# A four-layer graph network: the second node stage divided over two loops, and carries placed by one product a tile

## The chip, the cores and the metric

One NeuronCore of a Trainium2 chip runs the kernel. The metric is device time in microseconds (us) of one execution, and the number given is the median of several. PE is TensorE (PEld its loading of weights), DVE is VectorE, ACT ScalarE, POOL GpSimd; SP is the engine that issues most of the transfers (SPq its queue).

## The reference

The graph has N = 100000 nodes with 96 features and E = 25000 edges, sorted by their target `dst`. Four layers follow one another, each of the form x = x + layer(relu(layernorm(x))). The change lies in the third layer and behind the fourth:

- Layer 3 makes node_feat = BN(relu(h W_node + b)) for all nodes, BN being a normalization over all nodes. For every edge it makes a message BN(relu([h[src], h[dst], edge_feat] W_msg + b)), sums the messages of each target, and adds both sums to x.
- Layer 4 is attention: per edge a score for each of 8 heads, the exponent of it, a sum of weighted values and of weights for each target, and their quotient, added to x.

BN over the nodes needs the statistics of all nodes before any node_feat is final, and BN over the messages needs those of all messages.

## The kernel before

Edges come in 200 tiles of 125, four tiles to a group, so 50 groups (`GR`), which is the number of steps of an edge loop. Nodes come in blocks of 1024 (`BLK`), 128 partitions by 8, so 98 blocks (`NB`), the last one smaller. The program is a sequence of blocks that end in a barrier of all engines. Inside one, every engine has a program of its own; `pipeline(eng, items, depth, step)` runs `step` once for each group (written out for the first eight and the last ones, a loop of four between), and semaphores order the engines. `ready` waits until item n is done, `free` until the buffer is free again (a ring of R = 4 or of 2), `landed` until a transfer has arrived, `left` until the store out of a buffer has arrived. Each engine works through its list in order, so whatever stands in front of an instruction holds it up. SP's list holds the waits as well as the transfers.

The stages around the change, in order:

1. The node stage (from L1159) makes x2 and relu(h W_node + b), which goes to `f_table` as 96 features by 1024 nodes for each block. It gathers BN statistics.
2. The second message stage (from L1532) makes the message of every edge, reduces each tile with a product against the matrix of equal targets `S`, and leaves the sums in `U` (`edge_rows`), 97 numbers an edge. Beside it runs **the second node stage**: `blocks(at)` (L1564) gives two node blocks to each of 49 steps. For each, SP loads `FT` (L1595) and `XN` (L1598), ACT applies the BN affine (`affine_of`, L1622), PE turns eight pieces of 96 x 128 (`turn_rows`, L1672) into one bank `pO`, DVE adds them onto the rows of x2 in two halves (`add_rows`, L1746), and SP stores the result to `out` (L1590, in the step two behind, ahead of the loads). SP's step is: row of targets (L1582), edge attributes (L1585), stores of the blocks two steps back, loads of this step's blocks, and a store of kept rows `keep_rows` (L1603, four steps back).
3. `carry_block` (L841): a run of equal targets can go on from one tile into the next. The sums at the tiles' ends (`tails`) and beginnings (`heads`) are loaded, multiplied by `joins`, and give `carry` and `back.carry`: what each tile has to add to its first, or last, target. After this the BN of the messages is folded (L1797).
4. The carries' stage (from L1810, names with l2b). For each group `Totals.pick_first` (L912) makes on DVE, for `first_row` and `last_row` and for two halves of the tiles, the rows that belong to one tile, by a multiplication with the mask `tile_sel` (L917). `Totals.place` (L921) multiplies them with the carries on PE, four products for each tile, 100 rows of weights each (L929). `Totals.add` (L933) adds the result to `U`; DVE applies the BN affine, adds the kept rows `KP` and writes the final rows of the edges' targets back into `U` (L1870). SP loads `KP` (L1824) and stores the rows (L1829); POOL scatters those of each target's last edge to `out` (L1841), which overwrites rows that the second node stage has stored.
5. The attention's message stage (from L1874), its `carry_block`, and its carries' stage (from L2034, names with l3b), the last one. That has one side only (`first_row`), so two products a tile. POOL scatters 96 features an edge to `out` (`send`, L945).

`place` is, without its waits:

```
for u in range(GT):
    for i, (_, what) in enumerate(self.sides):
        for h in range(2):
            last = pe.matmul(self.pcar[k][:, u * self.w:(u + 1) * self.w], self.pick[k][:, 2 * i + h, u, :], what[:, h, 0:self.w],
                             start=(i == 0 and h == 0), stop=(2 * i + h == parts - 1))
```

Of the kernel before, what the change touches and what calls it, by code (L numbers as in the profile page):

```python
# [8 lines left out]
ALU = mybir.AluOpType  # L9
ACT = mybir.ActivationFunctionType  # L10

D = 96
EP = 125
# [120 lines left out]
def build(nc, A, out):  # L134
# [12 lines left out]
    HB = HI // 2  # L147
    IW = max(HI, NP)
    assert E == ET * EP and ET % (2 * GT) == 0 and NB % 2 == 0 and TAILP * TAILG == N - FULL * BLK
    assert HB <= 512 and TC <= 128  # L150
# [9 lines left out]
    keep_rows = internal("keep_rows", E)  # L160

    ctx = ExitStack()
    with ctx:
# [35 lines left out]
        tile_sel = sb("tile_sel", [TC, 2, ET])  # L199
# [126 lines left out]
        with ExitStack() as c:  # L326
# [106 lines left out]
            with nc.Block() as block:  # L433
# [42 lines left out]
                def _(pool):  # L476
                    pool.memset(dnext_row[:, :, :], -1).then_inc(s_fill, 1)
                    pool.memset(ident[:, :], 0.0).then_inc(s_fill, 1)
                    pool.memset(tile_sel[:, :, :], 0.0).then_inc(s_fill, 1)
                    pool.memset(earlier[:, :, :], 1.0).then_inc(s_fill, 1)  # L480
                    for k in range(R):
# [16 lines left out]
                    pool.wait_ge(s_fill, 4 + R)  # L498
# [3 lines left out]
                    pool.affine_select(out=tile_sel[:, :, :], in_=tile_sel[:, :, :], compare_op=ALU.not_equal, fill=1.0,  # L502
                                       base=0, pattern=[[TC, 2], [-1, ET]], channel_multiplier=1).then_inc(s_const, 1)
# [87 lines left out]
                def _(pe):  # L591
# [23 lines left out]
                    pe.wait_ge(s_const, 12)  # L615
# [45 lines left out]
                def _(v):  # L661
# [13 lines left out]
                    v.wait_ge(s_const, 12)  # L675
# [158 lines left out]
                    me.done(v.tensor_scalar(need_blocks[:, 0, :], need_blocks[:, 1, :], 1.0, None, ALU.add))  # L834
                    v.wait_ge(s_w, NW)
# [5 lines left out]
        def carry_block(U, width, tag, back=None):  # L841

            with ExitStack() as c:
# [3 lines left out]
                s_t, s_c, s_e = sem(f"{tag}_tails_loaded"), sem(f"{tag}_carried"), sem(f"{tag}_carry_ready")  # L847
                s_hd, s_jt, s_jc, s_bk = sem(f"{tag}_heads_loaded"), sem(f"{tag}_joins_turned"), sem(f"{tag}_joins_kept"), sem(f"{tag}_carried_back")
                with nc.Block() as block:
                    @block.sync  # L850
                    def _(sp):
                        for h in range(2):
                            sp.dma_start(tails[:, h, 0:width], U[EP - 1:EP, h * TC:(h + 1) * TC, 0:width]).then_inc(s_t, 16)
                        if back:
                            for h in range(2):
                                sp.dma_start(back.heads[:, h, 0:width], U[0:1, h * TC:(h + 1) * TC, 0:width]).then_inc(s_hd, 16)
                            sp.wait_ge(s_hd, 32)
                        sp.wait_ge(s_t, 32)

# [41 lines left out]
        class Totals:  # L901
# [3 lines left out]
            def __init__(self, tag, c, width, back=None):  # L905
                self.w = width
                self.sides = [(first_row, carry)] + ([(last_row, back.carry)] if back else [])
                self.pick = [sb(f"{tag}_pick{k}", [TC, 2 * len(self.sides), GT, EP], c=c) for k in range(2)]
                self.pcar = [pb(f"{tag}_pcar{k}", [EP, 512], c) for k in range(2)]
                self.s_pick, self.s_car, self.s_used = sem(f"{tag}_picked"), sem(f"{tag}_carries_placed"), sem(f"{tag}_carries_used")  # L910

            def pick_first(self, v, at):  # L912
                free(v, self.s_car, at, 2)
                shape = [TC, GT, EP]
                for i, (rows, _) in enumerate(self.sides):
                    for h in range(2):
                        last = v.tensor_tensor(self.pick[at.pair()][:, 2 * i + h, :, :], rows[:, h:h + 1, :].to_broadcast(shape),  # L917
                                               tile_sel[:, h, bass.ds(GT * at.n, GT)].rearrange("p (u a) -> p u a", a=1).to_broadcast(shape), ALU.mult)
                last.then_inc(self.s_pick, 1)

            def place(self, pe, at):  # L921
                k = at.pair()
                ready(pe, self.s_pick, at)
                free(pe, self.s_used, at, 2)
                parts = 2 * len(self.sides)
                for u in range(GT):
                    for i, (_, what) in enumerate(self.sides):
                        for h in range(2):
# [1183 lines left out]
```

## Time and profile before

| | |
|---|---|
| median of 3 runs | 3949.3 us (3939.67 to 3961.84) |
| profiled execution | 3961.03 us, span 3959.3 us |
| busy: PE, DVE, POOL, ACT | 79%, 76%, 61%, 40% of the span |
| DMA in the mean | 138 GB/s |
| mean granted TensorE clock | 0.779 of full |

Busy shares over the whole span mix stages with different limits, so a stage is read by itself: its length from the first and last start of a line, its step from their distance, and its limit from what ends the waits in it. A clock of 1.00 is 2.4 GHz, one of 0.50 is 1.2 GHz. The DMA share is the mean over the core's 16 DMA engines. In the queue of SP an issue normally takes some 0.3 us; one that takes longer stands for a place in the hardware's queue.

### The profile page before, as it was taken

Reading aid. Unit: us, or ns where it says so; the run is one execution under the profiler, and the core shown is the slowest. Engines: PE = TensorE matmul, PEld = TensorE weight load, DVE = VectorE, ACT = ScalarE, POOL = GpSimd, SP = SyncE. Lnnn points to the kernel's source line nnn. Section 1 sums busy time; section 2 is a strip of 40 time slices with the busy share of each in tenths; the row PEclk is TensorE's granted clock in tenths of the full one; section 3 lists DMA queues with packets and bytes.
Section 4 is the critical chain, followed back from the end, with each engine's and each line's share of the span. In section 5 each row is a group of like instructions: output and inputs, shape, how many; then the busy total and the mean of one; then the engine's idle time right before and its main releaser. Section 6 shows DMA issues by size and latency. Waiting matters only on the chain. (4 is left out here: it accounts for less than half of the span.)

```text
span 3959.3 us, 72294 instructions
## 1 busy us (share of the span) xinstructions
PE 3140.8 (79%) x18155; PEld 2478.0 (63%) x18155; DVE 2997.5 (76%) x11055; ACT 1595.7 (40%) x3321; POOL 2401.9 (61%) x1828
## 2 busy tenths in 40 slices
PE   6668788875997888888885889888899778887554
PEld 1357677663665666656553566566799767777553
DVE  8868888865885999999985676667577578886554
ACT  0012222223443888888873444444000056663000
POOL 3588877877886777753234333332377765553887
PEclk9978888876777999999996777777555578886555
DMA  9546565573333777776656877777233232221221
GB/s 323 151 103 121 115 125 115 115 79 70 78 78 81 217 222 222 225 213 204 206 169 163 218 225 224 220 224 214 64 83 82 70 87 74 75 73 36 58 59 45
DMA packets 588161, 547.10 MB, mean 138 GB/s; under 512 B 431720, under 2 KB 477558, under 8 KB 587251
## 3 DMA queue, kind: packets, MB, share of 16 engines
q1 hardware_dynamic: 377425, 383.32, 35.4%
q0 software_dynamic: 185600, 85.32, 13.0%
q10 hardware_dynamic: 24994, 77.00, 5.5%
q14 instruction: 105, 0.86, 0.1%
q8 instruction: 37, 0.61, 0.1%
HBM read 334.92 MB, written 249.89 MB: 148 GB/s over the span
## 5 line engine op out<-in xcount | busy, mean ns | idle before, releaser
L1502 POOL DMA_INDIRECT l_x<-x_table,l_idx x200 | 246.6, 1233 | 421.9 <-issue 390.7
L531 POOL DMA_INDIRECT x_table<-l_tot,l_to x200 | 404.6, 2023 | 108.3 <-issue 55.8
L1261 POOL DMA_INDIRECT edge_rows<-x_table,dst_i x200 | 242.3, 1211 | 284.9 <-SPq L1233 200.2
L626 PEld LDWEIGHTS l_plook<-deg_h,l_hot 128*125 128x125 f16 x3200 | 313.7, 151 | 87.9 <-issue 87.5
L1841 POOL DMA_INDIRECT out_dram<-edge_rows,end_i x200 | 264.4, 1322 | 151.5 <-issue 141.3
L1502 POOL DMA_INDIRECT l_x<-out_dram,l_idx x200 | 245.7, 1229 | 181.5 <-issue 173.8
L626 PE MATMUL l_plook<-deg_h,l_hot 128*125 128x196 f16 x3200 | 322.9, 268 | 37.9 <-DVE l_sq L751 25.2
L513 POOL DMA_INDIRECT l_x<-in_x_dram,dst_i x200 | 249.5, 1248 | 139.0 <-DMA l_x<-in_x_dram,dst_i 74.9
L945 POOL DMA_INDIRECT out_dram<-l3b_o,l3b_idx x200 | 251.5, 1257 | 116.7 <-DVE l3b_o L2081 61.5
L1337 PE MATMUL n_pt<-ident,n_c 128*96 128x128 f32 x1566 | 209.8, 278 | 126.5 <-ACT n_c L1315 122.3
L1315 ACT ACTIVATE n_c<-n_x,n_shift,n_rstd 128x96 f32<-128x96 f32 (+1 forms) x783 | 290.2, 458 | 10.8 <-DVEq L1412 10.8
L1010 POOL DMA_INDIRECT l_x<-x_table,l_idx x200 | 250.4, 1252 | 69.4 <-issue 51.0
L1248 POOL DMA_INDIRECT agg_table<-edge_rows,end_i x200 | 238.1, 1191 | 78.7 <-issue 75.0
L287 ACT ACTIVATE l_w<-l_w,eps_col 125x8 f32<-125x8 f32 (+1 forms) x150 | 44.1, 294 | 566.5 <-DVE l_w L272 566.3
L929 PE MATMUL l3b_pcar<-carry,l3b_pick 100*125 100x104 f32 x800 | 183.2, 423 | 110.8 <-DVE l3b_pick L917 110.8
L1337 PEld LDWEIGHTS n_pt<-ident,n_c 128*96 128x96 f32 x1566 | 171.1, 129 | 152.7 <-ACT n_c L1315 97.7
L638 PE MATMUL l_ptot<-l_msg,l_same 125*125 125x96 f32 x1000 | 162.0, 334 | 120.2 <-ACT l_msg L584 120.2
L929 PEld LDWEIGHTS l3b_pcar<-carry,l3b_pick 100*125 100x125 f32 x800 | 171.6, 329 | 122.4 <-DVE l3b_pick L917 97.7
L1362 PEld LDWEIGHTS n_pz<-WsT,n_h 97*128 97x128 f32 x1566 | 209.9, 195 | 54.0 <-issue 3.7
L638 PEld LDWEIGHTS l_ptot<-l_msg,l_same 125*125 125x125 f32 x1000 | 153.0, 245 | 128.1 <-ACT l_msg L584 82.8
L1622 ACT ACTIVATE n_fa<-n_ft,node_ac 96x1024 f32<-96x1024 f32 x98 | 121.3, 1238 | 237.3 <-DMA n_ft<-f_table 124.0
L1272 ACT ACTIVATE n_h<-n_pt 96x512 f32<-96x512 f32 (+1 forms) x392 | 208.7, 584 | 19.3 <-PE n_pt L1337 18.5
(290 smaller groups left out, 8635.4 us busy)
## 6 DMA issues: line engine op xcount, KB each, us to landing
n_x<-x_table SPq DMA_DIRECT2D x194, 384.0 KB, 3.2
x_table<-in_x_dram SPq DMA_DIRECT2D x16, 2343.8 KB
n_ag<-agg_table SPq DMA_DIRECT2D x97, 384.0 KB, 4.6
x_table<-n_x SPq DMA_DIRECT2D x97, 384.0 KB
f_table<-n_f ACTq DMA_DIRECT2D x97, 384.0 KB, 4.0
n_ft<-f_table SPq DMA_DIRECT2D x97, 384.0 KB
out_dram<-n_x SPq DMA_DIRECT2D x97, 384.0 KB
agg_table<-zeros ACTq DMA_DIRECT2D x48, 768.0 KB
```

The costliest lines, as they stand in the source:

```text
L513: pool.indirect_dma_start(X[:, t, :], None, A["x"], bass.IndirectOffsetOnAxis(ap=dst_i[:, t:t + 1], axis=0)).then_inc(s_gat[g % R], 16)
L531: pool.indirect_dma_start(x1, bass.IndirectOffsetOnAxis(ap=to[g % R][:, u:u + 1], axis=0), TOT[g % R][:, u, :], None, compute_op=ALU.add). ...
L626: last = pe.matmul(plook[0:EP, u, k * LH:(k + 1) * LH], H[:, k, j, u * EP:(u + 1) * EP], deg_h[:, s, j, :], start=(j == 0 and s == 0), sto ...
L638: last = pe.matmul(ptot[k][:, i * D:(i + 1) * D], S[k][:, tri(j) + i * EP:tri(j) + (i + 1) * EP], MSG[k][:, j, :], start=(j == i), stop=(j ...
L929: last = pe.matmul(self.pcar[k][:, u * self.w:(u + 1) * self.w], self.pick[k][:, 2 * i + h, u, :], what[:, h, 0:self.w], start=(i == 0 and ...
L945: pool.indirect_dma_start(table, bass.IndirectOffsetOnAxis(ap=idx[at.slot][:, u:u + 1], axis=0), rows[at.slot][:, u, :], None, bounds_chec ...
L1010: pool.indirect_dma_start(X[at.slot][:, u, :], None, x1, bass.IndirectOffsetOnAxis(ap=idx[at.slot][:, u:u + 1], axis=0)).then_inc(s_gat[at ...
L1261: pool.indirect_dma_start(U[:, t, 0:D], None, x2, bass.IndirectOffsetOnAxis(ap=dst_i[:, t:t + 1], axis=0)).then_inc(s_xd, 16)
L1315: last = act.activation(C1[T][0:P, g, :], X[o.slot][0:P, g, :], ACT.Relu, bias=shift[T][0:P, g:g + 1], scale=norm[T].rstd[0:P, g:g + 1])
L1337: last = pe.transpose(p[:, g // 4, (g % 4) * P:(g % 4 + 1) * P], C[at.pair()][0:P, g, :], ident[0:P, 0:P])
L1502: pool.indirect_dma_start(X[at.slot][:, u, :], None, table, bass.IndirectOffsetOnAxis(ap=idx[at.slot][:, u:u + 1], axis=0)).then_inc(s_gat ...
L1841: pool.indirect_dma_start(out, bass.IndirectOffsetOnAxis(ap=end_i[:, t:t + 1], axis=0), U[:, t, 0:D], None, bounds_check=top, oob_is_err=F ...
```

## The change

The second node stage is divided. Its first 48 blocks (`HN`) stay in the second message stage, one a step. The other 50 move into the carries' stage, one a step, with buffers, a bank for each half, and semaphores of their own. POOL's scatter of a group there waits until the blocks that its rows lie in have been stored (`need_blocks[:, 1]`, `s_blocks`).

The carries are placed by one product a tile. `carry_block` stores `first_row` and `last_row` as two rows in DRAM (`side_table`), and the carries as rows of a second table. For each group SP loads the two rows (one in the last stage) of sides and of carries onto two partitions, and the product has two (one) rows of weights. The mask `tile_sel` and the multiplications by it go. `load_kept` is written out at its one use.

```
+    HN = GR // R * R
+    side_table = internal("side_table", 2, E)
+    carry_table = [internal(f"carry_table{k}", 2, ET * (D + HEADS)) for k in range(2)]
-        tile_sel = sb("tile_sel", [TC, 2, ET])
...
+                    me.done(v.tensor_scalar(need_blocks[:, 1, :], need_blocks[:, 0, :], float(HN), 1.0, ALU.subtract, ALU.max))
...
+                            by_tile_of = side_table.rearrange("w (h t e) -> t w h e", h=2, e=EP)
+                            for k, rows in enumerate((first_row, last_row)):
+                                sp.dma_start(by_tile_of[:, k], rows[:, :, :]).then_inc(s_sd, 16)
                             sp.wait_ge(s_hd, 32)
+                            sp.wait_ge(s_sd, 32)
                         sp.wait_ge(s_t, 32)
+                        sp.wait_ge(s_e, 1)
+                        sp.dma_start(rows_of[:, 0], carry[:, :, 0:width]).then_inc(s_put, 16)
+                        if back:
+                            sp.wait_ge(s_e, 2)
+                            sp.dma_start(rows_of[:, 1], back.carry[:, :, 0:width]).then_inc(s_put, 16)
+                        sp.wait_ge(s_put, 32 if back else 16)
...
-            def pick_first(self, v, at):
+            def load(self, sp, at):
+                free(sp, self.s_car, at, R)
+                sp_seen(sp)
+                sp.dma_start(self.side[at.slot][0:self.n, :], side_table[0:self.n, bass.ds(GE * at.n, GE)]).then_inc(self.s_side[at.slot], 16)
+                sp.dma_start(self.car[at.slot][0:self.n, :], self.table[0:self.n, bass.ds(GT * self.w * at.n, GT * self.w)]).then_inc(self.s_row[at.slot], 16)
             def place(self, pe, at):
-                ready(pe, self.s_pick, at)
+                landed(pe, self.s_side, at)
+                landed(pe, self.s_row, at)
...
                 for u in range(GT):
+                    last = pe.matmul(self.pcar[k][:, u * self.w:(u + 1) * self.w], self.side[at.slot][0:self.n, u * EP:(u + 1) * EP],
+                                     self.car[at.slot][0:self.n, u * self.w:(u + 1) * self.w], start=True, stop=True)
...
             def blocks(at):
-                pair = [At(2 * at.turn + (2 * at.slot + i) // R, (2 * at.slot + i) % R) for i in range(2)]
-                return [b for b in pair if is_item(b, NB)]
+                return [at] if is_item(at, HN) else []
...
+                        if is_block(at):
...
+                            free(sp, s_fa, at, R)
+                            sp_seen(sp)
+                            sp.dma_start(FT[at.slot][:, 0:G, 0:P], f_block(b, P, G)).then_inc(s_ft[at.slot], 16)
+                            left(sp, s_on, at)
+                            sp_seen(sp)
+                            sp.dma_start(XN[at.slot][0:P, 0:G, :].rearrange("p g f -> p (g f)"), one_block(x2, b)).then_inc(s_xn[at.slot], 16)
                         if is_item(at, GR):
+                            tot.load(sp, at)
                             ...
+                        o = at.back(2)
+                        if is_block(o):
...
+                            sp.wait_ge(s_o, 2 * o.n + 2)
+                            sp_seen(sp)
+                            sp.dma_start(one_block(out, b), XN[o.slot][0:P, 0:G, :].rearrange("p g f -> p (g f)")).then_inc(s_on[o.slot], 16)
+                        o = at.back(3)
+                        if is_block(o):
+                            landed(sp, s_on, o)
+                            sp_seen(sp)
+                            sp.sem_inc(s_blocks, 1)
...
+                        blocks_kept = pool.value_load(need_blocks[0:1, 1, t:t + 1], min_val=1, max_val=NB - HN)
+                        pool.wait_ge(s_blocks, blocks_kept)
+                        seen(pool)
...
                         if is_item(at, GR):
                             tot.place(pe, at)
+                        for h in range(2):
+                            turn_rows(at.back(1), h)
...
-                        if is_item(at, GR):
-                            tot.pick_first(v, at)
+                        for h in range(2):
+                            add_rows(at.back(1), h)
                         o = at.back(1)
                         ...
```

ACT gets a program in the carries' stage that applies the affine to one block a step. In the last stage SP's step becomes `tot.load` and the load of `KP`, and DVE's `pick_first` goes.

## Rows read from the trace of the kernel before

**Rows 1.** Windows: busy us by engine, PEclk, DMA share, GB/s; steady stretches of three stages.
```profile
2145.00:2695.00 550.00, 482.03 (x2287) 328.82 (x2286) 377.64 (x1104) 249.03 (x367) 201.78 (x164) 0.75 0.79 223
2852.00:3131.00 279.00, 279.00 (x1331) 279.00 (x1331) 210.51 (x459) 0.00 (x0) 217.33 (x163) 0.50 0.36 83
3209.00:3578.00 369.00, 301.15 (x2216) 285.84 (x2214) 315.37 (x1065) 243.38 (x341) 210.48 (x172) 0.87 0.28 73
```

**Rows 2.** Timeline of SP's queue (start us, length us): the first transfers of stages.
```profile
2103.73 0.33 SPq L1582 DMA_DIRECT2D l_row<-in_dst_dram  x1
...
2787.24 1.77 SPq L853 DMA_DIRECT2D tails<-edge_rows  x2
...
2802.63 3.22 SPq L1824 DMA_DIRECT2D l2b_keep<-keep_rows  x3
...
3161.65 0.28 SPq L1903 DMA_DIRECT2D l_row<-in_dst_dram  x1
```

**Rows 3.** One line's instructions: duration min/median/max ns, first and last start us.
```profile
L1773 DVE SCALAR_TENSOR_TENSOR l_base<-l_pf,affine x50: 543/547/558, 2141.9 to 2779.6; 125x384 f32<-125x384 f32 x50
...
L1870 DVE TENSOR_TENSOR edge_rows<-l2b_keep,l2b_w x50: 557/557/559, 2814.4 to 3143.7; 125x384 f32 x40, 125x384 f32<-125x384 f32 x10
```

**Rows 4.** DMA issues: count and KB each.
```profile
n_ft<-f_table SPq DMA_DIRECT2D x97, 384.0 KB
...
l2b_keep<-keep_rows SPq DMA_DIRECT2D x50, 187.5 KB
```

**Rows 5.** Short windows, columns as in rows 1: last, message (two) and carries' stage.
```profile
3636.00:3645.50 9.50, 9.21 (x44) 8.96 (x44) 6.69 (x16) 0.00 (x0) 2.64 (x3) 0.50 0.38 97
2506.50:2509.50 3.00, 2.18 (x21) 2.02 (x21) 1.91 (x5) 2.09 (x3) 0.00 (x0) 1.00 0.37 106
...
2510.00:2512.50 2.50, 0.59 (x4) 0.27 (x4) 1.10 (x3) 1.00 (x1) 2.11 (x2) 1.00 1.07 323
2902.50:2908.50 6.00, 6.00 (x30) 6.00 (x30) 4.35 (x10) 0.00 (x0) 5.05 (x4) 0.50 0.39 91
```

**Rows 6.** Timeline of SP's queue in the second message stage.
```profile
2506.99 2.91 SPq L1590 DMA_DIRECT2D out_dram<-n_x  x2
...
2517.05 3.05 SPq L1585 DMA_DIRECT2D l_e<-in_edge_attr_dram  x1
```

**Rows 7.** Timeline of SP's queue in the first message stage, three pairs apart.
```profile
923.19 1.14 SPq L994 DMA_DIRECT2D l_row<-in_dst_dram  x1
...
933.29 0.41 SPq L994 DMA_DIRECT2D l_row<-in_dst_dram  x1
```

**Rows 8.** Windows of 13 us in the second message stage, columns as in rows 1.
```profile
2444.00:2457.00 13.00, 13.00 (x40) 7.95 (x40) 7.55 (x19) 5.27 (x8) 2.72 (x3) 0.50 0.68 194
2626.00:2639.00 13.00, 11.24 (x67) 6.91 (x65) 9.58 (x30) 7.08 (x11) 4.84 (x4) 1.00 0.87 241
```

**Rows 9.** Groups by line: busy us, mean ns of one | idle us before, releasers.
```profile
L945 POOL DMA_INDIRECT out_dram<-l3b_o,l3b_idx x200 | 251.5, 1257 | 116.7 <-DVE l3b_o L2081 61.5 <-issue 54.8 <-DMA out_dram<-l3b_o,l3b_idx 0.3
...
L929 PE MATMUL l2b_pcar<-carry,l2b_pick 100*125 100x97 f32 x800 | 209.1, 416 | 3.9 <-DVE l2b_pick L917 3.9
...
L1746 DVE TENSOR_TENSOR n_x<-n_po,n_x 128x384 f32<-128x384 f32 x196 | 107.4, 548 | 29.2 <-PE n_po L1672 21.9 <-DVE l_c L1520 6.8
...
L917 DVE TENSOR_TENSOR l2b_pick<-first_row,tile_sel 100x500 f32<-100x500 f32 x100 | 63.3, 673 | 1.6 <-PEq L184 1.0
```

**Rows 10.** Waits of DVE, 2145 to 2695: us in total, times, longest.
```profile
DVE l_same L319 <- DMA l_row<-in_dst_dram: 71.2, 35, 3.2
DVE l_rstd L292 <- ACT l_w L287: 57.7, 41, 3.1
```

**Rows 11.** Timeline of PE at half clock in the second message stage.
```profile
2491.60 0.85 PE L1672 MATMUL n_po<-ident,n_fa 96*128 96x96 f32 x4
```

**Rows 12.** Timeline of PE and ACT in the second layer's carry block.
```profile
2792.31 1.65 PE L870 MATMUL l_pc<-tails,joins 100*100 100x97 f32 x8 [4.52 <-DMA tails<-edge_rows]
...
2795.77 0.33 ACT L891 ACTIVATE l_carry_back<-l_pback 100x194 f32<-100x194 f32 x1 [1.43 <-PE l_pback L878]
```

More of the change, by code:

```diff
@@ L147, in build @@
     HB = HI // 2
+    HN = GR // R * R
     IW = max(HI, NP)
     assert E == ET * EP and ET % (2 * GT) == 0 and NB % 2 == 0 and TAILP * TAILG == N - FULL * BLK
+    assert GR >= HN >= NB - GR and HN < NB
     assert HB <= 512 and TC <= 128
@@ L614, in _ @@
                     pe.wait_ge(s_w, NWE)
-                    pe.wait_ge(s_const, 12)
+                    pe.wait_ge(s_const, 11)
                     def step(at):
@@ L905, in __init__ @@
             def __init__(self, tag, c, width, back=None):
-                self.w = width
-                self.sides = [(first_row, carry)] + ([(last_row, back.carry)] if back else [])
-                self.pick = [sb(f"{tag}_pick{k}", [TC, 2 * len(self.sides), GT, EP], c=c) for k in range(2)]
+                self.w, self.n, self.table = width, 2 if back else 1, carry_table[0 if back else 1]
+                self.side = [sb(f"{tag}_side{k}", [2, GE], c=c) for k in range(R)]
+                self.car = [sb(f"{tag}_car{k}", [2, GT * width], c=c) for k in range(R)]
@@ L909, in __init__ @@
                 self.pcar = [pb(f"{tag}_pcar{k}", [EP, 512], c) for k in range(2)]
-                self.s_pick, self.s_car, self.s_used = sem(f"{tag}_picked"), sem(f"{tag}_carries_placed"), sem(f"{tag}_carries_used")
-            def pick_first(self, v, at):
[L913 to L919, printed above, removed]
+                self.s_side, self.s_row = ring_sems(f"{tag}_sides_loaded"), ring_sems(f"{tag}_carries_loaded")
@@ L921, in place @@
             def place(self, pe, at):
                 k = at.pair()
-                ready(pe, self.s_pick, at)
+                landed(pe, self.s_side, at)
+                landed(pe, self.s_row, at)
                 free(pe, self.s_used, at, 2)
-                parts = 2 * len(self.sides)
                 for u in range(GT):
-                    for i, (_, what) in enumerate(self.sides):
-                        for h in range(2):
-                            last = pe.matmul(self.pcar[k][:, u * self.w:(u + 1) * self.w], self.pick[k][:, 2 * i + h, u, :], what[:, h, 0:self.w],
-                                             start=(i == 0 and h == 0), stop=(2 * i + h == parts - 1))
+                    last = pe.matmul(self.pcar[k][:, u * self.w:(u + 1) * self.w], self.side[at.slot][0:self.n, u * EP:(u + 1) * EP],
+                                     self.car[at.slot][0:self.n, u * self.w:(u + 1) * self.w], start=True, stop=True)
@@ L1843, in _, with step, turn_rows @@
                     pool.wait_ge(s_put, 16 * ET)
+                @block.scalar
+                def _(act):
+                    def step(at):
+                        if is_block(at):
+                            P, G = shape(node_block(at))
+                            landed(act, s_ft, at)
+                            if not (at.fixed and at.n < 2):
+                                act.wait_ge(s_ot, 2 * at.n - 2)
+                            act.activation(FA[at.pair()][:, 0:G, 0:P], FT[at.slot][:, 0:G, 0:P], ACT.Identity,
+                                           bias=node_ac[:, 1:2], scale=node_ac[:, 0:1]).then_inc(s_fa, 1)
+                    pipeline(act, NB - HN, 0, step)
                 @block.tensor
                 def _(pe):
+                    def turn_rows(at, h):
+                        if is_block(at):
+                            P, G = shape(node_block(at))
+                            g0, n = halves(G)[h]
+                            ready(pe, s_fa, at)
+                            if not (at.fixed and at.n == 0):
+                                pe.wait_ge(s_o, 2 * at.n + h - 1)
+                            for g in range(n):
+                                last = pe.transpose(pO[h][0:P, g * D:(g + 1) * D], FA[at.pair()][:, g0 + g, 0:P], ident[0:D, 0:D])
+                            last.then_inc(s_ot, 1)
                     def step(at):
```

58 lines of the change are left out of this document (40 added, 18 removed).

## The prediction

> **What bounds the kernel now.** The page's chain names only the last store, so I read in the order stages, steps, waits, transfers. The busy times by stage [rows 1] show four loops of 50 groups: the second message stage, its carries' stage, the attention's message stage and its carries' stage. The change alters the first, second and fourth; only for the third is nothing edited. The marks [rows 2, 3] give lengths. The second message stage runs from its first transfer at 2103.7 to the first load of its carries at 2787.2: 683.5 us, of which 49 steps from 2141.9 to 2779.6 take 637.7, **13.01 us a step**; 38.2 go ahead and 7.6 behind. Its carries' stage runs from 2802.6 to 3161.7 (359 us): 12.4 to the end of the first result, 49 steps of (3143.7 - 2814.4) / 49 = **6.72 us**, 17.4 behind.
>
> In the message stage no engine is full: PE 88%, DVE 69%, ACT 45%, DMA 0.79 in the mean [rows 1]. The mean hides the answer. In a stretch of the last stage where SP has only kept rows to load (187.5 KB each, 125 partitions [rows 4]), the share stays at 0.38 and the rate at 97 GB/s [rows 5]: some six of sixteen engines work, for 192 kB / 97 = 1.98 us a transfer. In the message stage stretches of about 1.0 alternate with ones of 0.37 [rows 5]: the same few engines go on alone while the rest have run dry. SP's issues there take up to 3 us [rows 6], against 0.33 for the stage's first [rows 2], so SP stands against a full queue. I read this as: **the few engines that carry the 125-row transfers never stop, and their queue is the step.**
>
> That is also a rule of the Trainium skill (DMA: Bandwidth & Descriptors, section on why a DMA increments its semaphore by 16): a DMA from SP is spread over the largest number up to 16 that divides its slowest dimensions, so 125 rows go over 5 engines, 96 or 128 over all. The rows agree, 0.38 against 5/16 = 0.31. By the mean share alone, which counts all engines alike, the sum would be that of the second rival.
>
> **The price of a block on these engines.** A step carries two node blocks (three transfers of 384 KB each), a row of targets, the edge attributes, a store of kept rows [rows 4] and four gathers of 48 kB. Kept rows 1.98; targets (125 x 500 numbers) 250 kB at the 106 GB/s of the low stretch [rows 5] 2.36; attributes 1.0, since a row and a group of attributes of the first message stage, also in 500 pieces, follow every 3.4 us (923.19 to 933.29, three pairs) [rows 7]; gathers 192 kB at 323 GB/s [rows 5] 0.6: 5.9. Where TensorE's clock is full, the stage moves 241 GB/s against 223 in the mean [rows 1, 8]: a step there is 13.01 x 223 / 241 = 12.0 us, which leaves (12.0 - 5.9) / 2 = **3.1 us a block**. Bounds: 1.18 MB at the best 2.5 us (323 GB/s) is 3.65; below, 3.0, if the step's other terms are 0.1 larger. I take 3.1, from the steps themselves.
>
> **Message stage, one block a step (48 of 98).** Transfers: 12.0 - 3.1 = 8.9 us. DVE: 377.6 us busy over 550 / 13.01 = 42.3 steps is 8.9 a step; two additions of 548 ns go [rows 9], 7.8 stay, with the wait for the root of 57.7 / 42.3 = 1.4 [rows 10]: 9.2. TensorE: where it ran at half clock it was busy all the time and 194 GB/s moved [rows 8], so 13.01 x 223 / 194 = 15.0 us a step; eight turns less, at 0.85 for four at that clock [rows 11], 13.3. Between 12.0 and 15.0 the mean of 13.0 makes a third of the steps slow; if that third stays, the new step is 2/3 x 9.2 + 1/3 x 13.3 = 10.6. With fewer transfers to wait for (DVE lost 71.2 us to rows of targets [rows 10]) I take **10.5**; 5 us of the 38.2 ahead go, as only half of the first blocks stand before the third row. So 33 + 49 x 10.5 + 8 = 555, against 683.5: **-128**. Bounds 9.4 (DVE alone) and 11.4 (half of the steps slow): -182 to -84.
>
> **Carries' stage.** TensorE sets its step now, busy 279 of 279 us [rows 1]: 16 products, each a pair of overlapping records of 416 ns [rows 9], one product every 0.42 us, make 6.7. The new form has four products. No row shows one with two rows of weights; at the price of those with 100 they take 1.7 us, and up to three times that would still hide. DVE loses four multiplications by the mask of tiles at 0.67 [rows 9] and gains two additions of 0.55. None of this is a gain of its own, because a block arrives: on the busy engines kept rows in and out with the scatter now take 5.2 us (the stretch of 6.0 us at 0.39 [rows 5], less 0.8 that I allow for the first to be issued and start), a block 3.1, the two small loads on two partitions 0.1: **8.4 us a step**, above 6.72. POOL's four scatters lie below that, 1.26 us and some 0.3 of idle each, as in the last stage (251.5 + 54.8 us for 200 [rows 9]), 6.1 in all, with the added load and wait for block counts (not shown; between 0 and 0.6, two such gaps; I take 0.3). That wait binds only near the end, since group g needs some 1.96g - 45 blocks of the second half.
>
> SP's queue gets five more transfers a step. What is behind them: the store of the block waits for DVE's additions, then SP waits for the store before it to land, and behind that wait stand the next loads. The loop through them is: store of kept rows and block 1.1 us, loads 2.9 of issuing, landing 3.3 (tails issued to 2789.0, used from 2792.3 [rows 2, 12]), four products 1.7, turns and additions 2.2, six operations of DVE to the result 3.0: 14.2 us. It spans two steps, since loads run two steps ahead, so 7.1 a step; covered by 8.4. Ahead: the first result needs blocks 0 and 1 and group 0's rows first, 17.5 for 12.4; behind: landing and counting of the last store before the last scatters, 20 for 17.4. So 17.5 + 49 x 8.4 + 20 = 449: **+90**. Bounds: 7.6 (kept rows twice 1.98, scatter 0.6, block 3.0) and 9.9 (the whole 6.0, 3.65, 0.2): +51 to +164.
>
> **The small parts.** Each carry block now stores its carries and waits: 0.3 to issue and 3.3 to land behind the last copy at 2795.77 [rows 12], 3.6 for each of the two; the rows of sides are stored earlier, under tails and heads, and cost up to 3 if that cover were short. The last stage's first small loads land 0.8 later than its first pick was ready: together **+8** (4 to 14). In the last stage POOL sets the step: its scatters and the gaps between them make 306 us, and of its 61.5 us of waiting for DVE's results [rows 9] most lies before its first scatter, so what DVE and TensorE lose there is hidden: nothing. The mask of tiles was made on POOL while it stood idle before the first gather, and one more operation on 200 block counts comes at the end of the first stage: nothing, and under 1 us if neither is covered.
>
> **Sum.** -128 + 90 + 8 = **-30 us**. The profiled execution took 3961.0 (span 3959.3 and 1.7 around it) and would take 3931; the median of the runs, 3949.3, is 11.7 lower, so I forecast **3919**.
>
> **Rivals.**
> First, slower: the carries' stage becomes a chain. SP can't run two steps ahead, since a 500-piece transfer holds it until the queue has room (up to 3 us, as above), so the small loads come behind two blocks and two kept transfers, and TensorE takes the turn of the last block only behind the products that need them. If 2.1 of the 3.3 us of landing show in each step, it is 10.5: 37.5 + 49 x 10.5 - 359 = +193, in all +73, 4022. It decides from a step of 9.0 on, where the gain is gone. For it: the engines have no slack to catch up. Against: the loop of 14.2 us.
> Second, faster: those few engines are not the limit, block packets go by beside the others, and the carries' step is the loop's 7.1 us: 37.5 + 49 x 7.1 - 359 = +26, in all -94, 3855. Against it stand the stretches of 0.37.
> Third, no change: the message stage falls only to 11.2 us, because TensorE stays slow more often and DVE, now as long as the transfers, can't make it up: -94 + 90 + 8 = +4, 3953.
> Fourth, slower: TensorE's clock stays at half throughout the message stage. At half clock the new step is 13.3 (above): 41 + 49 x 13.3 - 683.5 = +9, in all +107, 4056. In this trace a lighter stage did not run at a lower clock: the attention's message stage has PE 82% busy at 0.87, the second one 88% at 0.75 [rows 1]. The Trainium skill (TensorE: Matmul & The Clock Gate, section on the HAM clock gate) holds that half clock is the default and activity lifts it, which speaks for this rival, since the change takes TensorE work out of the stage.
>
> **How the numbers follow.** The forecast's mechanism gets 0.56, of which 0.38 falls faster by over 0.5% (20 us, about what can be told from no change) and 0.18 within it; the second rival 0.15 faster, the third 0.09 same, the first 0.15 and the fourth 0.05 slower. Faster 0.53, same 0.27, slower 0.20. The forecast's own range, from the steps' likelier ends (10.0 to 11.0, 8.0 to 8.9), is -74 to +19 us: 3875 to 3968. The stated range reaches down past the second rival, to 3840, and up to 3995, short of the first.
>
> **What would show it.** Right: the message stage at 555 us and about 10.5 a step with shorter stretches of 0.37; the carries' stage longer, near 450, PE and DVE there below 70% and 60%, the DMA share up from 0.36 to some 0.75 with SP's issues long; the last stage unchanged. Wrong: a carries' stage at or under 400 (second rival) or over 500 (first); a message stage above 600 with the clock at 0.5 (fourth).

## Result and profile after

The changed kernel takes **3834.5 us** (median of four runs, 3832.5 to 3836.2) where the kernel before, measured beside it, took 3949.1 (3939.7 to 3961.8): a ratio of **0.9708, with an interval of 0.968 to 0.9736**. The forecast was 3919 us, with a range from 3840 to 3995: the sign was right, the gain was nearly four times the forecast one (-115 us for -30), and the range missed it by 5.5 us. The profiled execution has a span of 3830.7 us for 3959.3; it is the fastest of its kernel, and the one before among the slowest, so the stages below add up to 129 us and not to 115.

The marks of the stages in SP's queue, after (start us, length us), to be set beside [rows 2]:

```profile
2106.10 0.34 SPq L1583 DMA_DIRECT2D l_row<-in_dst_dram  x1
...
2585.78 0.94 SPq L856 DMA_DIRECT2D tails<-edge_rows  x1
...
2603.78 0.35 SPq L1841 DMA_DIRECT2D n2b_ft<-f_table  x1
...
3041.18 0.28 SPq L1979 DMA_DIRECT2D l_row<-in_dst_dram  x1
```

The second message stage went from 683.5 to 2585.8 - 2106.1 = **479.7 us (-203.8, forecast -128)**. The carry block with the fold behind it went from 15.4 to 18.0. The carries' stage went from 359.0 to 3041.2 - 2603.8 = **437.4 us (+78.4, forecast +90)**. The steps, from the first and the last of 50 like instructions (answering [rows 3]):

```profile
L1774 DVE SCALAR_TENSOR_TENSOR l_base<-l_pf,affine x50: 557/557/559, 2138.7 to 2578.1; 125x384 f32<-125x384 f32 x50
...
L1946 DVE TENSOR_TENSOR edge_rows<-l2b_keep,l2b_w x50: 557/557/558, 2620.8 to 3023.9; 125x384 f32 x40, 125x384 f32<-125x384 f32 x10
```

A step of the message stage takes (2578.1 - 2138.7) / 49 = **8.97 us** for 13.01, and one of the carries' stage **8.23 us** for 6.72. The windows of the two and of the attention's message stage, columns as in [rows 1]:

```profile
2145.00:2560.00 415.00, 379.79 (x2163) 245.98 (x2162) 363.10 (x1125) 223.87 (x359) 222.78 (x178) 0.96 0.71 196
2660.00:3010.00 350.00, 144.48 (x672) 125.91 (x672) 152.89 (x373) 52.06 (x42) 200.86 (x169) 0.50 0.73 208
3090.00:3450.00 360.00, 290.55 (x2179) 275.50 (x2177) 310.17 (x1047) 239.78 (x335) 205.75 (x168) 0.88 0.28 74
```

TensorE's granted clock in the message stage rose from 0.75 to **0.96**, that is, from a mixture of 1.2 and 2.4 GHz to nearly always 2.4. In the carries' stage TensorE, full before, is busy 41% of the time, and the DMA share doubled from 0.36 to 0.73. The third stage is as it was. What DVE waits for in the message stage (2145 to 2560; us in total, times, longest) answers to [rows 10]:

```profile
DVE l_rstd L295 <- ACT l_w L290: 25.1, 31, 1.8
DVE l_same L322 <- PE l_pu L1723: 7.6, 4, 4.5
```

The 71.2 us of waiting for rows of targets are gone, and the wait for the root fell from 57.7 to 25.1 us. In the carries' stage (2660 to 3010) the waits are on transfers:

```profile
ACT n2b_fa L1894 <- DMA n2b_ft<-f_table: 299.8, 42, 8.1
PE l2b_pcar L939 <- DMA l2b_car<-carry_table: 207.8, 42, 5.5
```

The last stage is shorter too, which the prediction had at nothing. Its group on POOL, after, beside the first of [rows 9]:

```profile
L955 POOL DMA_INDIRECT out_dram<-l3b_o,l3b_idx x200 | 242.3, 1211 | 120.4 <-issue 114.6 <-DVE l3b_o L2161 5.8
```

A scatter takes 1211 ns for 1257: 200 of them make 9 us of the 10.4 by which that stage shrank (325.5 to 315.1 us from its first load). So -203.8 + 78.4 - 10.4 and + 2.6 and 2.4 for the two carry blocks is -130.8; the stages ahead take 2.4 more, which leaves -128.4 of the -128.6 between the two spans.

### The profile page after: what moved, and what is told of

It is laid out like the page before. It is cut to its first block and busy times, and to the rows that moved or that the text cites. A ratio compares the mean times of both kernels' runs of the same rounds, so it can differ in the third digit from the quotient of the medians.

```text
span 3830.7 us, 69484 instructions
## 1 busy us (share of the span) xinstructions
PE 2734.2 (71%) x16555; PEld 2082.3 (54%) x16555; DVE 2814.7 (73%) x10756; ACT 1600.7 (42%) x3321; POOL 2371.4 (62%) x1826
## 5 line engine op out<-in xcount | busy, mean ns | idle before, releaser
L1882 POOL DMA_INDIRECT out_dram<-edge_rows,end_i x200 | 239.6, 1198 | 244.7 <-issue 155.2
L955 POOL DMA_INDIRECT out_dram<-l3b_o,l3b_idx x200 | 242.3, 1211 | 120.4 <-issue 114.6
L939 PE MATMUL l2b_pcar<-l2b_car,l2b_side 2*125 2x97 f32 x400 | 98.3, 422 | 244.8 <-DMA l2b_car<-carry_table 243.6
L939 PEld LDWEIGHTS l2b_pcar<-l2b_car,l2b_side 2*125 2x125 f32 x400 | 87.5, 321 | 258.1 <-DMA l2b_side<-side_table 205.0
L939 PE MATMUL l3b_pcar<-l3b_car,l3b_side 1*125 1x104 f32 x400 | 99.5, 425 | 179.1 <-DVE l3b_t L946 169.7
L1930 DVE TENSOR_TENSOR n2b_x<-n2b_po,n2b_x 128x384 f32<-128x384 f32 (+1 forms) x100 | 55.1, 556 | 232.0 <-PE n2b_po L1908 229.6
```

The source lines that it names most:

```text
L955: pool.indirect_dma_start(table, bass.IndirectOffsetOnAxis(ap=idx[at.slot][:, u:u + 1], axis=0), rows[at.slot][:, u, :], None, bounds_chec ...
L1882: pool.indirect_dma_start(out, bass.IndirectOffsetOnAxis(ap=end_i[:, t:t + 1], axis=0), U[:, t, 0:D], None, bounds_check=top, oob_is_err=F ...
```

## Experiments

Four questions: what each half of the change is worth alone; why the message stage gave 76 us more than forecast; what sets the carries' new step; and whether that can be had for less. The diffs are against the changed kernel unless another is named, and shortened where they have `...`. Runs 3, 4, 5, 9 and 10 are of one execution each. How far a step moves by itself shows where a stage was left alone: the message stage takes 8.88 to 9.10 us in four kernels (the changed one, runs 2, 7 and 10), the carries' stage 8.23 to 8.29 in three (the changed one, runs 3 and 4).

**1. Placing alone.** Both blocks stay in the message stage; the carries are placed by one product per tile.

```diff
             def blocks(at):
-                return [at] if is_item(at, HN) else []
+                pair = [At(2 * at.turn + (2 * at.slot + i) // R, (2 * at.slot + i) % R) for i in range(2)]
+                return [b for b in pair if is_item(b, NB)]
...
```

> One product per tile in both carries' stages, but all 98 blocks in the second message stage, two a step, as before. Both theories of the message stage expect 683 us for it (683.5 before). Its carries' stage has TensorE's 16 products gone and no blocks: if POOL's scatters and their gaps set it, 6.1 to 6.4 us a step and 325 to 335 us; if the engines that take the 125-row transfers set it, 5.2 a step, 280. If the placing is what shortened the last stage, that stage is 10 us shorter here too. In all 3949 - 30 - 10 + 5 = 3914 by POOL, 3865 by the engines.

Measured: 3930.2 us, ratio 0.9924 (0.989 to 0.9957), where 3914 was expected by POOL. The carries' stage runs from 2806.5 to 3142.2: 335.7 us, at the upper end of what POOL's scatters were expected to make it. They start from 2814.3 to 3138.3, 6.51 us for four. The last results of DVE stand long before that:

```profile
L1871 DVE TENSOR_TENSOR edge_rows<-l2b_keep,l2b_w x50: 557/557/560, 2812.7 to 3041.9; 125x384 f32 x40, 125x384 f32<-125x384 f32 x10
```

Its step is 4.68 us, so the kept rows in and out take no more than that on their engines; the prediction's 5.2, with the scatter, was too much. Placing alone is worth 25 us (3930.2 for 3955.0 of the kernel before, measured beside it).

**2. Division alone.** The blocks are divided, but the carries are picked by masks and placed by 16 products as before. In DVE's step the masks stand ahead of the block's additions.

```diff
                     def step(at):
+                        if is_item(at, GR):
+                            tot.pick_first(v, at)
                         for h in range(2):
                             add_rows(at.back(1), h)
...
```

> The blocks are divided as in the changed kernel, but the carries are placed by 16 products from masks, as before. Message stage 480 us as in the changed kernel. Carries' stage: if TensorE sets it there, 16 products (6.7 us a step at half clock) and the block's eight turns (1.7 to 3.4) make 8.4 to 10.1 a step, 450 to 530 us; if the transfers set it, 8.2 as with the new placing, 435. The last stage is 325 us if the masks' multiplications on DVE are what held POOL's scatters there, 315 if it was something else. In all 3834 + 10 + (0 to 90) - 5: 3840 to 3930.

Measured: **4114.2 us, ratio 1.0414** (1.0377 to 1.0451). The carries' stage takes 715.5 us, 13.85 a step, far more than expected. Its timeline (start us, length us, engine, line, idle before in brackets):

```profile
2903.65 1.26 DVE L923 TENSOR_TENSOR l2b_pick<-last_row,tile_sel 100x500 f32<-100x500 f32 x2
2904.96 1.16 PE L935 MATMUL l2b_pcar<-carry,l2b_pick 100*125 100x97 f32 x4 [5.70 <-DVE l2b_pick L923]
...
2910.95 1.04 PE L935 MATMUL l2b_pcar<-l_carry_back,l2b_pick 100*125 100x97 f32 x4
2911.58 1.40 PEld L1912 LDWEIGHTS n2b_po<-ident,n2b_fa 96*128 96x128 f32 x8
2911.79 1.48 PE L1912 MATMUL n2b_po<-ident,n2b_fa 96*128 96x96 f32 x8
2912.67 1.20 DVE L1934 TENSOR_TENSOR n2b_x<-n2b_po,n2b_x 128x384 f32<-128x384 f32 x2 [7.77 <-PE n2b_po L1912]
...
2916.01 0.56 DVE L1952 TENSOR_TENSOR edge_rows<-l2b_keep,l2b_w 125x384 f32 x1
2916.63 1.27 DVE L923 TENSOR_TENSOR l2b_pick<-first_row,tile_sel 100x500 f32<-100x500 f32 x2
```

TensorE's 16 products and turns (2904.96 to 2913.3) and DVE's additions, results and next masks take turns and overlap by only 0.6 us: the turns stand behind the products on TensorE, the additions wait for the turns, and the next masks stand behind the additions on DVE. With masks made a step earlier this might be less; that was not tried. As written, the halves need each other: +159 us (4114.2 for 3955.0) and -25 alone, -115 together.

Both kernels also bear on the last stage. It takes 326.0 us with the masks (division alone) and 314.3 without (placing alone). With the masks, POOL's scatters there take 1260 ns:

```profile
L951 POOL DMA_INDIRECT out_dram<-l3b_o,l3b_idx x200 | 252.1, 1260 | 119.6 <-issue 115.4 <-DVE l3b_o L2163 4.3
```

Without them, 1208:

```profile
L955 POOL DMA_INDIRECT out_dram<-l3b_o,l3b_idx x200 | 241.7, 1208 | 117.1 <-issue 111.9 <-DVE l3b_o L2086 4.9 <-DMA out_dram<-l3b_o,l3b_idx 0.3
```

That DVE's multiplications by the masks lengthened them shows where the two meet. In the kernel before, a scatter that begins with a multiplication takes 1.68 us, and its neighbours 1.19:

```profile
3647.05 1.19 POOL L945 DMA_INDIRECT out_dram<-l3b_o,l3b_idx  x1 [0.30 <-issue]
...
3648.49 1.26 DVE L917 TENSOR_TENSOR l3b_pick<-first_row,tile_sel 100x500 f32<-100x500 f32 x2
3648.55 1.68 POOL L945 DMA_INDIRECT out_dram<-l3b_o,l3b_idx  x1 [0.30 <-issue]
...
3650.53 1.19 POOL L945 DMA_INDIRECT out_dram<-l3b_o,l3b_idx  x1 [0.30 <-issue]
```

Of all 200 there, the 40 that begin under such a multiplication take 1471 ns in the mean, and the 85 that begin while DVE does nothing 1190, as those do in the three other kernels. So the 50 ns in the mean are some 0.28 us on one scatter in five. The masks are not alone in this: in the changed kernel 16 of the 22 that begin under the addition of kept rows take over 1.3 us. The Trainium skill (SBUF — State Buffer, section on SBUF's two separate sides) says that a DVE operation with two inputs in SBUF can hold a pair of ports that POOL shares, against a POOL operation that reads SBUF. The trace agrees in sign for these two operations, but not for every one with two inputs: none of the 19 scatters that begin under `l3b_o<-l3b_t,l3b_z` is long. That the ports are the way is not shown.

**3 and 4. TensorE's work or the transfers?** The second block's turns alone, and its transfers alone, put back into the changed message stage.

```diff
-                            for g in range(n):
+                            for g in [*range(n)] * 2:
                                 last = pe.transpose(pO[0:P, g * D:(g + 1) * D], FA[b.pair()][:, g0 + g, 0:P], ident[0:D, 0:D])
```

> The changed kernel with each of the block's eight turns in the second message stage done twice, into the same place: TensorE has the work of two blocks a step again, the transfers and DVE's additions are those of one block. If the transfers of the second block were what held the message stage, the step goes from 8.97 to at most 9.5 us and the clock stays above 0.9; if TensorE's work did, the step is 10.5 to 12 and the clock falls towards 0.75.

```diff
-                            sp.dma_start(one_block(out, b), XN[b.slot]...)
+                            for to in (one_block(out, b), one_block(out, b.back(-HN)), one_block(agg1, b)):
+                                sp.dma_start(to, XN[b.slot]...)
...
+                            sp.dma_start(FT2[:, :, :], f_block(b.back(-HN), NP, NG)).then_inc(s_ft2[b.slot], 16)
```

> The changed kernel with the transfers of a second block in each step of the second message stage and nothing computed from them: one more load of a block of f into a spare buffer, and the finished block stored three times instead of once (to two places that nothing reads before they are written again). If the transfers of the second block held the message stage, the step goes from 8.97 back to 11.5 to 13 us and TensorE's clock falls below 0.85; if TensorE's work did, the step stays below 9.6.

Measured: 3830.0 and 4014.6 us. With the work alone, the marks of the step:

```profile
L1774 DVE SCALAR_TENSOR_TENSOR l_base<-l_pf,affine x50: 557/558/559, 2133.4 to 2568.5; 125x384 f32<-125x384 f32 x50
```

and the window of the stage, columns as in [rows 1]:

```profile
2140.00:2555.00 415.00, 395.01 (x2549) 270.74 (x2548) 368.17 (x1135) 227.02 (x364) 221.38 (x178) 1.00 0.72 198
```

With the transfers alone, the marks of the step:

```profile
L1782 DVE SCALAR_TENSOR_TENSOR l_base<-l_pf,affine x50: 557/557/559, 2144.4 to 2756.1; 125x384 f32<-125x384 f32 x50
```

and the window:

```profile
2150.00:2740.00 590.00, 519.01 (x2178) 329.24 (x2177) 375.24 (x1134) 228.60 (x365) 217.00 (x179) 0.72 0.81 231
```

More work for TensorE leaves the step at 8.88 us and the clock at 1.00. The transfers bring back 12.48 us, a clock of 0.72 and, on DVE, waiting for rows of targets (us in total, times, longest):

```profile
DVE l_same L322 <- DMA l_row<-in_dst_dram: 56.4, 35, 2.7
```

In run 4 SP also has to wait until the extra load of the step before has landed (not in the lines shown); it never stood there, its waits for semaphores in this window are 3.8 us in all. So **the second block's transfers held the old message stage, and the lower clock came with them**: alone they bring back 3.5 of the 4.0 us between 8.97 and 13.01, and TensorE did the same work per step in run 4 as in the changed kernel, but spread over 12.5 us instead of 9. The Trainium skill (TensorE: Matmul & The Clock Gate, section on how HAM oscillation bites in real kernels) describes this, TensorE falling back to half clock when its stretches of work alternate with waits for transfers; runs 3 and 4 agree, 1.00 against 0.72. The second block's additions on DVE and its affine on ACT were not put back by themselves.

**5. The old message stage with its 125-row transfers cut into 112 and 13 rows.** The diff is against the kernel before; attributes and stored rows are cut likewise.

```diff
+        def in_two(sp, to, src, sem):
+            for a, b in ((0, 112), (112, EP)):
+                sp.dma_start(to[a:b], src[a:b]).then_inc(sem, 16)
...
-                            sp.dma_start(ROW[at.slot][:, :], edge_row(A["dst"], at.n)).then_inc(s_row[at.slot], 16)
+                            in_two(sp, ROW[at.slot][:, :], edge_row(A["dst"], at.n), s_row[at.slot])
...
```

> The kernel before with each transfer on 125 partitions of its second message stage (targets, attributes, stored rows) issued as two, on 112 and on 13 partitions; nothing else changes. If the few engines that carry these transfers set that stage's step, as the prediction has it, their load falls to that of the others and the step goes from 13.0 us to between 9.9 and 11 (DVE's 8.9 and its wait for the root), with the clock above 0.85. If the two blocks' bytes on all engines set it, the step stays between 12.3 and 13.3.

Measured: 3910.4 us. The step falls to (2725.3 - 2148.8) / 49 = 11.77 us, between the two expectations. The marks of the step, the window, and two waits in it:

```profile
L1777 DVE SCALAR_TENSOR_TENSOR l_base<-l_pf,affine x50: 543/547/558, 2148.8 to 2725.3; 125x384 f32<-125x384 f32 x50
...
2160.00:2700.00 540.00, 471.71 (x2500) 339.57 (x2499) 411.04 (x1199) 272.72 (x401) 215.10 (x176) 0.83 0.89 247
...
DVE l_same L323 <- DMA l_row<-in_dst_dram: 13.5, 21, 1.2
...
PE n_po L1676 <- DVE n_x L1750: 63.2, 55, 2.3
```

The few engines were a limit, since cutting the rows alone gives 1.24 us a step, but not one with DVE right behind it: at 0.89 of all engines and a clock of 0.83 something else holds 11.77. DVE's wait for rows of targets is nearly gone (13.5 us for 71.2), yet the clock is not full; TensorE's idle time, 68 us, is nearly all waiting for DVE's additions of the two blocks (63.2 us; 55.1 in the kernel before). So the lower clock of the old stage does not hang on the few engines' queue alone. What holds 11.77 stays open.

**6 to 8. What sets the carries' new step.** The few engines' queue, or the loop through the small loads? First the cut rows (in both stages), then the small loads one step earlier, then both.

```diff
-                            sp.dma_start(KP[at.slot][:, :, :], one_group(keep_groups, at.n)).then_inc(s_kp[at.slot], 16)
+                            in_two(sp, KP[at.slot][:, :, :], one_group(keep_groups, at.n), s_kp[at.slot])
...
-                            sp.dma_start(one_group(keep_groups, o.n), U[:, bass.ds(GT * o.n, GT), 0:D]).then_inc(s_kept[o.slot], 16)
+                            in_two(sp, one_group(keep_groups, o.n), U[:, bass.ds(GT * o.n, GT), 0:D], s_kept[o.slot])
```

> The changed kernel with the transfers on 125 partitions of the second message stage and of its carries' stage (kept rows in and out) issued as two, on 112 and on 13 partitions. Carries' stage: if the few engines' queue sets its step (8.23 us), it goes to 6.2 to 7.2, 330 to 380 us for 437. If the loop through the small loads sets it (kept rows stored, a block's store, loads issued, 5 us until the carries land, products, turns, additions, rows), the step stays within 7.8 and 8.4. Message stage: DVE-bound by either, 8.6 to 9.0 a step for 8.97. In all 3760 by the first, 3830 by the second.

```diff
+                    tot.load(sp, At(0, 0))
+
                     def step(at):
+                        if is_item(at.back(-1), GR):
+                            tot.load(sp, at.back(-1))
                         if is_block(at):
...
                         if is_item(at, GR):
-                            tot.load(sp, at)
                             free(sp, s_x3, at, R)
...
```

> The changed kernel with the two small loads of the second layer's carries' stage issued one step earlier and ahead of the block's loads; the same transfers in all. If the loop through the small loads sets the step, it goes from 8.23 to between 6.2 (POOL's scatters) and 7.2 us, the stage from 437 to 335 to 385, and the total to 3735 to 3785. If the transfers set it, the step stays at 8.0 to 8.3 and the total within 10 us of 3834.

> Both edits together. If the loop sets the step now and the few engines come next, this is faster than the early loads alone by 20 us or more; if POOL or the bytes on all engines come next, the two are within 10 us of each other. By either 3720 to 3785.

Measured: 3768.4 us (ratio 0.9507, 0.9477 to 0.9537), 3840.8 (0.9708, 0.9677 to 0.9739) and **3719.8 (0.9404, 0.9377 to 0.9431)**. The marks of the step in the carries' stage, with cut rows:

```profile
L1950 DVE TENSOR_TENSOR edge_rows<-l2b_keep,l2b_w x50: 557/557/616, 2592.9 to 2959.5; 125x384 f32 x40, 125x384 f32<-125x384 f32 x10
```

With early loads:

```profile
L1949 DVE TENSOR_TENSOR edge_rows<-l2b_keep,l2b_w x50: 557/557/589, 2613.4 to 3026.0; 125x384 f32 x40, 125x384 f32<-125x384 f32 x10
```

With both:

```profile
L1953 DVE TENSOR_TENSOR edge_rows<-l2b_keep,l2b_w x50: 557/557/559, 2577.2 to 2855.9; 125x384 f32 x40, 125x384 f32<-125x384 f32 x10
```

and a window of that stage, with both:

```profile
2620.00:2830.00 210.00, 126.23 (x576) 107.95 (x576) 133.19 (x325) 45.53 (x37) 153.41 (x127) 0.50 1.09 297
```

The steps are **7.48, 8.42 and 5.69 us**, for 8.23, and the stages 398.3, 442.2 and 349.8 us, for 437.4. Two limits lie one behind the other, in the order contrary to the one that run 8's expectation named: the few engines at 8.2 to 8.4, where the early loads are worth nothing, and behind them the loop at 7.5, which shows only when the rows are cut. With both gone, the share of the engines is 1.09 in the mean, at 297 GB/s (the fullest windows of the kernel before have 1.07 [rows 5]). DVE's results end at 2855.9, and POOL's scatters, 6.6 us for four, end the stage 60 us later: there the stage is POOL's. In the message stage the cut rows give 8.34 us in run 6 for 8.97, with DVE 94% busy (361.6 of 385 us) and the clock at 1.00: only there is it DVE's.

```profile
L1778 DVE SCALAR_TENSOR_TENSOR l_base<-l_pf,affine x50: 556/557/559, 2143.5 to 2552.0; 125x384 f32<-125x384 f32 x50
...
2150.00:2535.00 385.00, 360.98 (x2165) 238.84 (x2164) 361.62 (x1127) 225.42 (x360) 234.25 (x178) 1.00 0.82 212
```

**9 and 10. Is it the rows?** The gain of a cut could come from issuing two transfers instead of one. So the same transfers are cut along their columns, and then the kept rows of the carries' stage at another row. The diffs are against run 8's.

```diff
-            for a, b in ((0, 112), (112, EP)):
-                sp.dma_start(to[a:b], src[a:b]).then_inc(sem, 16)
+            half = to.shape[1] // 2
+            for h in range(2):
+                sp.dma_start(to[:, h * half:(h + 1) * half], src[:, h * half:(h + 1) * half]).then_inc(sem, 16)
```

> As the kernel with both edits, but each of the 125-row transfers is cut along its columns instead of its rows: two transfers of 125 rows and half the bytes each. As many transfers are issued as with 112 and 13 rows, and their rows are spread as before. If the number of engines that take them is what counted, the steps are those without the cut: 8.9 to 9.1 us in the message stage (8.97) and 8.2 to 8.8 in the carries' stage (8.42 with the early loads alone). If it was the issuing as two, they are 8.34 and 5.69 as with the cut of rows.

```diff
-            for a, b in ((0, 112), (112, EP)):
+            for a, b in ((0, 64), (64, EP)):
```

> The early loads, and the kept rows of the carries' stage cut at another row: 64 and 61 instead of 112 and 13; the message stage is uncut. If a transfer goes over the largest number up to 16 of engines that divides its rows, 61 rows (a prime) go over one engine, 92 kB on it where five had 38 kB each: the step in the carries' stage is 9.5 to 12.5 us if loads and stores meet on the same engine, 6.5 to 8.5 if not. If two transfers of fewer rows each are better in any cut, the step is 5.7 to 6.0 as with 112 and 13.

Measured: 3862.3 and 4162.9 us. Cut along columns, the steps are 9.31 us in the message stage and 8.39 in the carries' stage: no gain.

```profile
L1779 DVE SCALAR_TENSOR_TENSOR l_base<-l_pf,affine x50: 557/558/559, 2141.9 to 2598.0; 125x384 f32<-125x384 f32 x50
...
L1954 DVE TENSOR_TENSOR edge_rows<-l2b_keep,l2b_w x50: 557/557/559, 2634.6 to 3045.8; 125x384 f32 x40, 125x384 f32<-125x384 f32 x10
```

Cut at row 64, the carries' step is **14.89 us**, beyond the expected 9.5 to 12.5. Its marks:

```profile
L1953 DVE TENSOR_TENSOR edge_rows<-l2b_keep,l2b_w x50: 557/557/559, 2612.9 to 3342.5; 125x384 f32 x40, 125x384 f32<-125x384 f32 x10
```

and a window:

```profile
2660.00:3000.00 340.00, 77.13 (x352) 65.99 (x352) 81.27 (x198) 27.27 (x22) 116.49 (x98) 0.50 0.42 117
```

The same bytes in as many transfers take 5.69 or 14.89 us, by where the rows are cut. The engines' mean share falls to 0.42 while the step grows: fewer of them do the work.

The traces also show how many. They record each update that a transfer makes to its semaphore. In the carries' stage one buffer for kept rows is loaded 13 times, with 78 updates uncut, 390 cut at 112, 234 cut at 64 and 156 cut along columns: 6, 30, 18 and 12 a load. A load of a block, on 96 or 128 rows, has 16. Of the six, in the changed kernel, one comes at 2605.82 us, right behind the issue at 2605.36, and five from 2610.74 to 2611.04, when the rows land. Read as one update for all engines that have no part, and one for each that has, that is 5 engines for 125 rows, 16 and 13 for the cut at 112, 16 and 1 for the cut at 64, and 5 twice for the cut along columns.

An estimate by the rule of the Trainium skill (DMA: Bandwidth & Descriptors, section on why a DMA increments its semaphore by 16: the largest number up to 16 that divides the rows, taken from the lowest engine up) gives the bytes on the busiest engine. A block is 3 x 384 KB over 16, 73.7 kB; four scatters 12; kept rows, 1536 bytes each and moved twice, come to 8, 25 or 65 rows an engine when cut at 112, uncut or cut at 64. That makes 110, 162 and 285 kB, and over 5.69, 8.42 and 14.89 us it is 19.4, 19.3 and 19.2 kB a microsecond: one rate for all three. For the message stage (targets 250 kB, attributes 8 and stored rows 192 on five engines; gathers and blocks on sixteen) the rate gives 12.9 us with two blocks (13.01 measured, 12.48 in run 4) and 9.1 with one (8.97). With two blocks and cut rows it gives 9.8, and run 5 has 11.77: there it isn't the limit. The estimate counts bytes alone, not pieces.

## Why the prediction fell short

**The picture was right in the main.** The queue of the engines that carry the 125-row transfers was a limit of the old step and is that of the new carries' step. Runs 9 and 10, and the count of updates (five engines, where the prediction read "some six"), show it on the carries' stage; run 5 shows it in part on the old message stage, 1.24 of 13.01 us.

**The step that failed is TensorE's clock in the message stage.** The prediction had the transfers at 8.9 us and DVE at 9.2, and the measured step is 8.97. It then kept the slow third of the steps, "if that third stays, the new step is 2/3 x 9.2 + 1/3 x 13.3 = 10.6", and took 10.5. That treated the half clock as a property of TensorE's work. Runs 3 and 4 show that it came with the second block's transfers: without them the clock is 0.96, and no third of the steps is slow. (10.5 - 8.97) x 49 = 75 us, all of the stage's miss and most of the total's. The lower bound was drawn at DVE with its wait for the root as it was, 9.4; the wait fell from 1.4 to 25.1 / 46 = 0.5 us a step.

**The fourth rival** (clock at half throughout) was the wrong way round: the clock rose. Less TensorE work per step was not less per microsecond: 2163 records in 415 us (5.2 a microsecond) for 2287 in 550 (4.2). **The third** (a message step of 11.2 us) is answered by the same 8.97.

**The carries' stage** was close: 8.23 a step for 8.4, to the end of the first result 17.6 us for 17.5, behind the last 16.7 for 20. But some of its terms were off and their errors cancelled, which is luck. By the estimate above, the kept rows with the scatter cost 4.6, not 5.2 (run 1 goes through them in 4.68), and a block 3.8, not the 3.1 taken; the bound of 3.65 was nearer. Products with two rows of weights cost 422 ns against 416 with 100. POOL's floor of 6.1 (6.4 with the added wait) is 6.5 in run 1, which has no such wait. The loop, 14.2 us over two steps, is 15.0 by run 6.

**The first rival** had the right chain at the wrong size: in the changed kernel the carries land 5 us after their issue, not 3.3, yet 8.23 stays under its 9.0, and run 7 shows that the chain costs nothing there. **The second** named nearly the time that came out (3855), by a carries' step of 7.1 that did not come: nearness by luck.

**The small parts.** The carry blocks cost 2.6 and 2.4 for 3.6 each. "What DVE and TensorE lose there is hidden: nothing" failed for the last stage: less work on DVE made POOL's own scatters shorter, 9 of the 10.4 us.

## What to carry to other kernels

Look at the number of rows of a transfer before its bytes: here the same kept rows, cut at row 112 instead of sent as 125, took the carries' step from 8.42 to 5.69 us, and cut at 64 to 14.89. The stage gained less, 442.2 to 349.8, because POOL's scatters came next. A low TensorE clock in a stage that waits for transfers need not stay when the transfers go (0.72 with them, 0.96 without), nor need it go with the waits alone (run 5, 0.83); test it by putting back the work and the transfers separately. And where a fix alone does nothing, it may be the second limit: the early loads were worth 0 us alone and some 49 behind the cut rows (3768 to 3720).

## What the runs showed that was not expected

TensorE at 95% busy with doubled turns was granted a clock of 1.00, while with fewer turns and more transfers it was busy 88% at 0.72. A scatter of POOL's that begins under one of DVE's multiplications by masks takes 1471 ns in the mean, for 1190. And three forms of one loop, from 5.7 to 14.9 us a step, agree on one rate for the busiest engine to about 1%.
